# Statistics and half the normalisation of the next x move to the first step of a batch in a cross-attention kernel

**Profiler page.** How to read it: one execution, slowest core, us unless ns; L and a number is a source line. 1 busy time by engine, 2 the same in 40 slices (tenths; PEclk the granted TensorE clock), 3 DMA queues, 4 the chain that set the end, 5 groups by cost and what they waited for, 6 DMA issues and landing times.

```text
span 2309.9 us, 58975 instructions
## 1 busy us (share of the span) xinstructions
PE 2222.4 (96%) x22032; PEld 1855.2 (80%) x22032; DVE 1297.1 (56%) x2696; ACT 1029.4 (45%) x4735; POOL 699.4 (30%) x793
## 2 busy tenths in 40 slices
PE   6999889999999999999999999999999999999998
PEld 5888678888888888888888888888888888888886
DVE  7333465655566655665555566656566555566542
ACT  3222254454444544444444454454454444454442
POOL 2000233333333323333333333333333333333231
PEclk9999999999999999999999999999999999999999
DMA  6342322322222222323222222232322222222221
GB/s 238 111 137 100 99 70 79 81 63 80 75 61 75 66 77 82 82 77 82 74 68 82 62 74 65 71 82 82 82 77 82 69 73 77 61 79 59 77 59 51
DMA packets 114308, 187.07 MB, mean 81 GB/s; under 512 B 42208, under 2 KB 42208, under 8 KB 114272
## 3 DMA queue, kind: packets, MB, share of 16 engines
q1 hardware_dynamic: 105632, 165.59, 26.0%
q10 hardware_dynamic: 8640, 20.98, 2.3%
HBM read 132.00 MB, written 54.53 MB: 81 GB/s over the span
## 4 chain that ended last, share of the span: by engine, by line
PE 67%; DVE 10%; ACT 6%; issue 5%; POOL 0%; DVEq 0%; POOLq 0%
PE bank L38 19%; PE bank L39 18%; PE bank L40 18%; PE bank L930 8%; ACT prob L855 6%; DVE x_n L153 3%; DVE x_stats L128 3%; PE bank L898 3%; DVE o_s L766 2%; DVE neg_max L744 1%; PE bank L950 1%; DVE x_mv L137 0%; DVE recip L759 0%; DVEq L743 0%; POOL x_s L167 0%
## 5 line engine op out<-in xcount | busy, mean ns | idle before, releaser
L696 POOL TENSOR_TENSOR prob<-prob,recip 128x308 f32<-128x308 f32 x512 | 390.3, 775 | 1264.4 <-DVE recip L759 1257.7
L855 ACT ACTIVATE prob<-bank,neg_max 128x77 f32<-128x77 f32 x2048 | 633.9, 337 | 294.4 <-DVE neg_max L744 294.4
L744 DVE TENSOR_REDUCE neg_max<-bank 128x4 f32<-128x308 f32 x512 | 235.2, 474 | 514.4 <-PE bank L930 507.1
L842 ACT ACTIVATE q_s<-bank,bq_c 128x512 f32<-128x512 f32 x256 | 175.9, 687 | 752.8 <-PE bank L40 723.4
L855 ACT ACTIVATION_READ_ACCUMULATOR prob<-bank,neg_max 128x1 f32 x2048 | 442.2, 216 | 0.0
L38 PE MATMUL bank<-wo_s,o_s 128*128 128x512 f32 x1024 | 423.2, 413 | 1.4 <-DVE o_s L766 1.4
L38 PE MATMUL bank<-x_s,wq_s 128*128 128x512 f32 x1024 | 415.5, 406 | 7.6 <-POOL x_s L167 7.2
L39 PE MATMUL bank<-x_s,wq_s 128*128 128x512 f32 x1024 | 407.4, 398 | 0.0
L40 PE MATMUL bank<-x_s,wq_s 128*128 128x512 f32 x1024 | 407.4, 398 | 0.0
L39 PE MATMUL bank<-wo_s,o_s 128*128 128x512 f32 x1024 | 405.9, 396 | 0.0
L40 PE MATMUL bank<-wo_s,o_s 128*128 128x512 f32 x1024 | 405.0, 395 | 0.0
(11 more groups left out here) (79 smaller groups left out, 2129.6 us busy)
## 6 DMA issues: line engine op xcount, KB each, us to landing
x_in<-in_x SPq DMA_DIRECT2D x32, 1024.0 KB, 5.5
v_r<-v_scratch SPq DMA_DIRECT2D x128, 256.0 KB
x_bo<-in_x SPq DMA_DIRECT2D x32, 1024.0 KB, 5.8
out<-o_out SPq DMA_DIRECT2D x128, 256.0 KB, 2.1
v_scratch<-v_st ACTq DMA_DIRECT2D x20, 512.0 KB, 3.6
k_scratch<-k_st ACTq DMA_DIRECT2D x40, 256.0 KB, 2.0
k_in<-k_scratch SPq DMA_DIRECT2D x32, 308.0 KB, 3.2
v_r<-v_scratch SPq DMA_DIRECT2D x128, 52.0 KB
```

The lines of the kernel that those rows point to most:

```text
L696: pool.tensor_tensor(pr, pr, rc[:, :, None].to_broadcast([P, 4, KEYS]), ALU.mult).then_inc(probs_ready, 1)
L744: nc.vector.tensor_reduce(neg_max[:, p % 2, 2 * h:2 * h + 2, :].rearrange("p t a -> p (t a)"), ps_s[h][:, 0:2 * W2].rearrange("p (t k) -> ...
L842: nc.scalar.activation(q_s[:, p % 2, :].rearrange("d (t q i) -> d q t i", t=QT, q=QUADS), ps_proj[Q_BANK[p]][:, :].rearrange("d (q t i) -> ...
L855: last = nc.scalar.activation(prob[:, p % 2, t, a, 0:KEYS], ps_s[h][:, n * KEYS:(n + 1) * KEYS], ACT.Exp, bias=neg_max[:, p % 2, t, a:a + ...
```

**Old kernel.**

- time, median of 3 runs: 2309.46 us (2307.84 to 2312.99)
- profiled execution, its own time: 2311.93 us
- its span in the trace: 2309.9 us
- PE busy: 2222.4 us (96%)
- PEld busy: 1855.2 us (80%)
- DVE busy: 1297.1 us (56%)
- ACT busy: 1029.4 us (45%)
- POOL busy: 699.4 us (30%)
- chain that ended last: PE, DVE, ACT, issue: 67%, 10%, 6%, 5%
- granted clock of PE, mean: 0.996

**Task.**

```python
# x: (32, 512, 512), context: (32, 77, 512), 16 heads of 64
xs = layernorm(x, ln_gamma, ln_beta)
xc = layernorm(context, ln_gamma, ln_beta)
q, k, v = heads(xs @ Wq + bq), heads(xc @ Wk + bk), heads(xc @ Wv + bv)
attn = softmax(q @ k.T / 8)
out = concat_heads(attn @ v) @ Wo + bo + x
```

**Change tried.** On DVE, the statistics of the next x go from the end of step 1 to step 0; they now stand ahead of the addition of the residual of output tile 3, which goes from step 1 to step 0. Two of the four tiles are normalised at the end of step 0, the other two at the place in step 2 where all four were. The low part of a half's result goes from the start of the step after it to the end of the step in which the half is weighed. On POOL the inverse deviation goes ahead of the division for pair 0. On ACT the call of `output_high` goes from the start of a step to the end of the one before. The rest of the diff gives `x_normalise` its tiles.

```diff
-def x_normalise(nc, dve, g, b):
-    for t in range(g["QT"]):
+def x_normalise(nc, dve, g, b, tiles):
+    for t in tiles:
...
# POOL
-                    divide(b, p - 1)
                     if p == 1 and not last:
                         x_inverse_deviation(pool, g, b + 1)
+                    divide(b, p - 1)
...
# DVE
                     if p == 0 and past >= 2:
                         add_residual(b - 2, 2, False)
-                    if p == 1 and past >= 2:
-                        add_residual(b - 2, 3, False)
-                    if p in (2, 3) and past >= 1:
-                        output_low(b - 1, p - 2)
...
                     if one:
                         reciprocals(*one)
-                    if p == 1 and not last:
+                    if p == 0 and not last:
                         x_statistics(nc, dve, g, b + 1, range(QT))
                         x_aggregate(nc, dve, g, b + 1)
+                    if p == 0 and past >= 2:
+                        add_residual(b - 2, 3, False)
+                    if p == 0 and not last:
+                        x_normalise(nc, dve, g, b + 1, range(0, 2))
                     if p == 2 and not last:
-                        x_normalise(nc, dve, g, b + 1)
+                        x_normalise(nc, dve, g, b + 1, range(2, QT))
+                    if p in (1, 2) and past >= 1:
+                        output_low(b - 1, p - 1)
...
# ACT
-                    if p in (2, 3) and past >= 1:
-                        output_high(b - 1, p - 2)
                     if p < 7:
                         query(b, p, past == 0)
                     if one:
                         exponentials(*one, past == 0)
+                    if p in (1, 2) and past >= 1:
+                        output_high(b - 1, p - 1)
```

More of the change, by code:

```diff
@@ L404, in group @@
                     x_aggregate(nc, dve, g, 0)
-                    x_normalise(nc, dve, g, 0)
+                    x_normalise(nc, dve, g, 0, range(RT))
                 if first:
```

**After the run.** New time over old: 0.9784, so faster.

The changed kernel takes 2258.72 us in the median of 4 runs (2257.19 to 2260.33), beside 2308.65 us (2307.12 to 2312.99) for the kernel before. The ratio is 0.9784, with an interval of 0.9771 to 0.9796: 49.9 us less. The span of the profiled execution is 2257.3 us.

What follows compares the result with a forecast made beforehand. PE was taken to bound every batch, waiting for DVE at two places; 1.3 us in 31 batches and 0.5 us in 30 make 55 us, less a few for new order, giving 2257 us, range 2247 to 2285.

Steps and rivals of the forecast that it cites:

- the low parts would follow the high parts tile by tile: First half of the values on DVE: statistics gone, low parts start about 1015.75, end 1018.3, before PE asks at about 1018.9.
- has to fit into step 0: Moved DVE work must fit step 0's 4.77 us idle: statistics with aggregation 2.9, two normalisations 0.7 to 2.2.
- Two normalisations: Normalising two tiles in step 0 on DVE: between 0.7 us (just fits) and 2.2 us (maxima slip by tenths to a microsecond).
- the wait for POOL's inverse deviation: Step 0 on DVE: first normalisations wait for POOL, one of two ways to hold back pair 0's maxima by 3 us.
- the way to slower: Step 0: DVE holds back pair 0's maxima by 3 us, second half waits 0.5 us longer: 2325 us; slower, chance 0.07.
- The sum: PE's two waits per batch: 1.3 us in 31 batches and 0.5 us in 30, 55 us saved.
- PE's wait for the low parts: Before the second half of the values: 1.44 us in each of 31 batches should go, counted as 1.3 us saved.
- the wait of its transposes for the normalisation: PE's transposes of the next x: 0.58 us in each of 30 batches should go, counted as 0.5 us saved.
- a few us for what new order costs: Allowance of a few us taken off the 55 us gain, with no place in the kernel given.
- the next x landing late: Step 0: x arrives late, the other way for DVE to hold back pair 0's maxima by 3 us; slower, 2325 us.

**Why the prediction was right.**

The forecast was 2257 us in a range of 2247 to 2285; the kernel took 2258.72. The main cause of the gain is that the statistics of the next x no longer stand on DVE ahead of the low parts of the first half of the values, which free the banks that PE needs for the second half: PE waited for these low parts 31 times, 44.7 us in all, and now does so twice, 5.9 us in all. With the statistics moved and the normalisation left whole in step 2 the kernel took 2266.88 us, 43.2 us under the kernel before measured beside it (2310.08); the whole change gave 49.9.

That the low parts would follow the high parts tile by tile, and be done before PE asks, was right in size too. I estimated a start 0.65 and an end 3.2 us after the start of the high parts; it is 0.63 and 3.11, and PE asks 0.7 us later (its scores start at 1062.87 and take 1.05). The move of the calls for high and low parts itself does nothing, going by the program: by itself it leaves the order of instructions on every engine as it was. No run has it alone.

That what is moved "has to fit into step 0" was the right test of the change. In a whole batch it fits by 0.18 us: so long DVE idles between the last normalisation of step 0 and the maxima of pair 0. With the statistics taken a second time, 2.47 us more on DVE in that step, the old wait was back 31 times and the kernel took 2292.25 us, although DVE is busy only 55% of the span. And the place matters, not only the order: with the low parts put ahead of the statistics and both kept in step 1, the first wait went away too, but the transposes then waited 2.3 us a batch for the normalisation, and the kernel took 2359.1 us, slower than before; some 27 us of that came with PE's clock, which fell behind this wait in two batches of three.

Two terms of that fit were off. Two normalisations were put at 0.7 us at best, from 0.65 us that the chain of waits shows; but the chain counts only the part that lies on it. The pair takes 1.00 us. And the wait for POOL's inverse deviation, 0.84 us, was named only in the way to slower, not in the sum. With the 2.86 us of statistics and aggregation that makes 4.70 of the 4.77 us that DVE idled in this step before; the residual addition takes nothing of them, since it stood between the two idle times already.

The sum had 1.3 us a batch for PE's wait for the low parts and 0.5 for the wait of its transposes for the normalisation, 55 us in all. Measured in one batch they are 1.21 and 0.47. Left out was a third saving of 0.24 us: the output projection used to wait a little for the low part of the second half, held back by the normalisation too. So a batch gained 1.93 us, more than the 1.8 forecast.

What gave something back lies in the first two batches, 5.3 us in all; the forecast had left a few us for what new order costs, without a place. In batch 0 it is a case that the prediction named as a way to slower, the next x landing late: the x of batch 1 is only being loaded then, DVE waits 2.43 us for it in step 0 with the maxima of pair 0 behind it, and PE waits 4.95 us. From the first scores to the first weighing of values that takes 48.2 us in place of 45.0. With batch 0 alone put back into its old order the stretch is 44.9 us, and the kernel took 2256.4 us, too near to 2258.72 for the times to tell the two apart. In batch 1 step 0 is short, since no output projection stands in it yet; what is moved doesn't fit there, PE waits 2.22 us for the low parts, and 2.0 us more are lost. The prediction was worked out on one batch in the middle and did not see this.

That the time came out within 2 us of the forecast is luck in part: 29 whole batches gained 55.8 us, more than the sum had for them, the first two gave 5.3 back, and the profiled executions differ by another 2.5 us before the first scores, which the change has no part in.

**What to carry to other kernels.**

Where one engine bounds a loop and waits for another in every turn, look at what stands in that engine's order just ahead of the instruction waited for, and move it to a step where the engine idles; its mean busy share says nothing on whether it fits there, the idle time of that one step does. Add up for that step the full durations and the waits for third engines, not the pieces that the chain shows. Then look at the first turns of the loop by themselves: the data of the moved work may not be there yet, and a step may be shorter than later.

**What the runs showed of the hardware.**

A wait of PE of 2.31 us in each batch cost more than its length. In the kernel with low parts and statistics both in step 1, the granted clock was 0.72 and 0.73 in the 6 us after that wait in two batches of three, and 1.00 in the third. Between 1042 and 1045 us of that trace it was 0.50, the level of 1.2 GHz in place of 2.4, and matmuls of 512 columns started 0.43 us apart, beside 0.234 us at the full clock. PE had been at work without a gap for 17 us and more ahead of the wait in each of the three batches. In the kernel before, after its waits of 1.14 us, the clock stays at 1.00 (1020 to 1034 us). The batch in which the clock did not fall behind the wait took 63.96 us, the others 65.39 and 65.21. The Trainium skill, in "TensorE: Matmul & The Clock Gate", part 1 on the clock gate, says that the gate watches PE's recent activity in a rhythm of its own that does not start with the kernel; the regular turn of two in three agrees with that, though no run here varied it.

The normalisation of one tile (128x512) on DVE took longer where POOL worked beside it all the time. The two views below are of that one line (number; shortest, median and longest in ns; first and last start), first of the kernel before, where most of it ran beside POOL's divisions and additions:

```profile
L153 DVE TENSOR_SCALAR x_n<-x_in,x_mv,x_rstd x128: 516/929/1532, 222.9 to 2163.2; 128x512 f32<-128x512 f32 x128
```

and of the changed kernel, where half of it runs in step 0 with POOL idle:

```profile
L153 DVE TENSOR_SCALAR x_n<-x_in,x_mv,x_rstd x128: 516/544/931, 220.5 to 2108.1; 128x512 f32<-128x512 f32 x128
```

In the batch shown above the two tiles of step 0 took 539 and 547 ns with POOL idle, and of the two of step 2 (518 and 931 ns) the longer one ran wholly beside POOL. The median falls from 929 to 544 ns, and the busy time of the line from 126.6 us (300 to 2250 us of the span) to 70.9 us (300 to 2200 us), for 120 tiles each. "GPSIMD Engine Reference" of the Trainium skill, section Specifications, says that POOL shares its SBUF interfaces with DVE and that some forms of DVE instruction contend for them; the durations agree, and no run here isolates it.
